# A cross-feature tower on eight cores: contraction from field 12 on, six banks for turned fields

## The diff under test

The contraction's sets are put between the turns of the last fields: V0 after field 12, V1 after field 14, V2 and later after field 15. Six banks hold turned fields; two of them are also the banks of the sums and of the projections, which wait until the fields in them are done. The waits for a bank stand at fields 6, 10 and 14 only. The products are dealt anew: VectorE has rows 1 to 7, 9 to 12, 15 and part of 14, GpSimd rows 8 and 13 and the rest of 14. The diagonal set is in the third chain. The projections are eight matmuls of 512 columns instead of 32 of 128. The DMA of the late weights waits for the first drained chain instead of the last gather.

```diff
--- before.py
+++ after.py
@@ -55,10 +55,9 @@

-POOL_SEGMENTS = [(8, 0, 8), (9, 0, 8), (12, 0, 4), (12, 4, 4), (12, 8, 3)]
-VEC_SEGMENTS = [(k, 0, k) for k in range(1, 8)] + [
-    (9, 8, 1), (10, 0, 3), (10, 3, 7), (11, 0, 1), (11, 1, 4), (11, 5, 6), (12, 11, 1), (13, 0, 5), (13, 5, 8),
-    (14, 0, 8), (14, 8, 6), (15, 0, 2), (15, 2, 4), (15, 6, 5), (15, 11, 4)]
+POOL_SEGMENTS = [(8, 0, 8), (13, 0, 8), (13, 8, 5), (14, 8, 3), (14, 11, 3)]
+VEC_SEGMENTS = [(k, 0, k) for k in (1, 2, 3, 4, 5, 6, 7, 9, 10, 11)] + [
+    (12, 0, 6), (12, 6, 6), (14, 0, 8), (15, 0, 2), (15, 2, 9), (15, 11, 4)]
 VEC_PAIRS = sum(n for _, _, n in VEC_SEGMENTS)
 POOL_PAIRS = sum(n for _, _, n in POOL_SEGMENTS)
 assert VEC_PAIRS + POOL_PAIRS == F * (F - 1) // 2
@@ -70,25 +69,29 @@
 V0, V1, V2, V3, V4, P0, MIX, DIAG, LAST_A, LAST_B = range(10)
 LOW, HIGH = 0, 1
 SETS = {
-    DIAG: (4, [("d", 0), ("d", 4), ("d", 8), ("d", 12)], LOW),
     V0: (4, [("v", 0), ("v", 4), ("v", 8), ("v", 12)], HIGH),
     V1: (4, [("v", 16), ("v", 20), ("v", 24), ("v", 28)], LOW),
     V2: (4, [("v", 32), ("v", 36), ("v", 40), ("v", 44)], HIGH),
     V3: (4, [("v", 48), ("v", 52), ("v", 56), ("v", 60)], LOW),
+    DIAG: (4, [("d", 0), ("d", 4), ("d", 8), ("d", 12)], LOW),
     P0: (4, [("p", 0), ("p", 4), ("p", 8), ("p", 12)], HIGH),
     V4: (4, [("v", 64), ("v", 68), ("v", 72), ("v", 76)], LOW),
     MIX: (4, [("p", 16), ("p", 20), ("v", 80), ("v", 84)], HIGH),
     LAST_A: (1, [("p", 24), ("p", 25), ("p", 26), ("v", 88)], LOW),
     LAST_B: (1, [("v", 89), ("v", 90), ("v", 91), ("v", 92)], HIGH),
 }
-SQUARES = [(0, 2), (2, 2), (4, 2), (6, 2), (8, 4), (12, 3), (15, 1)]
-
-CHAINS = [[V0, DIAG], [V1, V2], [V3, P0], [V4, MIX], [LAST_A, LAST_B]]
-DIAG_CHAIN = 0
+SQUARES = [(0, 2), (2, 2), (4, 2), (6, 2), (8, 4), (12, 4)]
+
+CHAINS = [[V0, V1], [V2, V3], [DIAG, P0], [V4, MIX], [LAST_A, LAST_B]]
+DIAG_CHAIN = 2
 CHAIN_BANK = [0, 1, 0, 1, 0]
 RELU_ORDER = [0, 1, 2, 3, 4]
 LAST_CHAIN = 4
-TB = 4
+TB = 6
+
+
+
+REUSE = {6: 10, 10: 14, 14: 16}


 def segments_before(segments, pairs):
@@ -174,8 +177,7 @@

         turn_bank = [ps(f"turn_bank{i}", [P, BANK]) for i in range(TB)]
         work_bank = [ps(f"work_bank{i}", [P, BANK]) for i in range(2)]
-        sum_bank = ps("sum_bank", [P, BANK])
-        proj_bank = ps("proj_bank", [P, BANK])
+        sum_bank, proj_bank = turn_bank[4:6]

         z_ps = [turn_bank[0][:, 0:O], turn_bank[1][:, 0:OV[0]]]
         zT_bank = turn_bank[2]
@@ -233,7 +235,7 @@
         @block.sync
         def _(sp):
             sp.dma_start(ids_sb[:, :], ids[:, :]).then_inc(ids_in, 16)
-            sp.wait_ge(gathered[F - 1], 16)
+            sp.wait_ge(work_drained, 1)
             sp.dma_start(late_sb[:, :], late[:, :]).then_inc(late_in, 16)
             sp.wait_ge(cleared, 1)
             sp.dma_start(mlp_a[DENSE_ROW:DENSE_ROW + O, :], dense_t[:, :]).then_inc(dense_in, 16)
@@ -302,21 +304,19 @@
                                        accum_out=z[:, Z_ACT[l] + i:Z_ACT[l] + i + 1]).then_inc(z_of_act, 1)

             act.dma_start(early_sb[:, :], early[:, :]).then_inc(early_in, 16)
-            for f in range(F - 1):
+            for f in range(F):
                 turn_copy(f)
                 if 4 <= f < 8:
                     square(f - 4)
-                if f == 12:
+                if f == 11:
                     square(4)
             square(5)
-            turn_copy(F - 1)
-            square(6)
             act.wait_ge(early_in, 16)
             relu_chain(0)
+            relu_chain(1)

             act.wait_ge(proj_filled, 1)
             act.activation(proj[:, :, :], proj_bank[:, :], ACT.Copy).then_inc(proj_copied, 1)
-            relu_chain(1)
             relu_chain(2)
             relu_chain(3)

@@ -358,11 +358,11 @@
         @block.tensor
         def _(pe):
             def turn(f):
+                if f in REUSE:
+
+                    pe.wait_ge(xt_ready, REUSE[f] - TB)
+                    pe.wait_ge(vec_done, max(segments_of_row(k) for k in range(REUSE[f] - TB)))
                 pe.wait_ge(gathered[f], 16)
-                if f >= TB:
-                    pe.wait_ge(xt_ready, f - TB + 1)
-                    if segments_of_row(f - TB):
-                        pe.wait_ge(vec_done, segments_of_row(f - TB))
                 for h in range(H):
                     last = pe.transpose(turn_bank[f % TB][:, P * h:P * h + P], X[:, f, P * h:P * h + P], ident)
                 last.then_inc(turned, 1)
@@ -396,6 +396,9 @@
             def add_chain(c):

                 pe.wait_ge(work_drained, RELU_ORDER.index(c) + 1)
+                if c == RELU_ORDER[0]:
+                    pe.wait_ge(xt_ready, F)
+                    pe.wait_ge(vec_done, segments_of_row(10))
                 first, final = c == RELU_ORDER[0], c == RELU_ORDER[-2]
                 for j in range(4):
                     last = pe.matmul(sum_bank[32 * j:32 * j + 32, 0:P], pick_diag if c == DIAG_CHAIN else pick_twice,
@@ -403,16 +406,15 @@
                 if final:
                     last.then_inc(chains_summed, 1)

-            def project(quarter):
-
-                pe.wait_ge(xt_ready, 4 * quarter + 4)
+            def project():
+
+                pe.wait_ge(xt_ready, F)
+                pe.wait_ge(vec_done, segments_of_row(11))
                 for h in range(H):
                     for j in range(4):
-                        last = pe.matmul(proj_bank[32 * j:32 * j + 32, P * quarter:P * quarter + P], WT[:, h, 48:80],
-                                         XT[:, 4 * quarter + j, P * h:P * h + P], start=(quarter == 0 and h == 0),
-                                         stop=(quarter == 3 and h == H - 1))
-                if quarter == 3:
-                    last.then_inc(proj_filled, 1)
+                        last = pe.matmul(proj_bank[32 * j:32 * j + 32, :], WT[:, h, 48:80],
+                                         XT[:, 4 * j:4 * j + 4, P * h:P * h + P], start=(h == 0), stop=(h == H - 1))
+                last.then_inc(proj_filled, 1)

             def turn_proj():
                 pe.wait_ge(proj_copied, 1)
@@ -460,19 +462,21 @@
                 return pe.matmul(hidden1_ps[c], weights[:, c, :], inputs[:, :], start=start, stop=not start)

             pe.wait_ge(early_in, 16)
-            for f in range(F):
+            for f in range(13):
                 turn(f)
             contract(V0)
+            turn(13)
+            turn(14)
+            contract(V1)
+            turn(15)
+            contract(V2)
+            contract(V3)
+            project()
+            add_chain(0)
             contract(DIAG)
-            contract(V1)
-            for quarter in range(4):
-                project(quarter)
-            contract(V2)
-            add_chain(0)
-            contract(V3)
-            turn_proj()
             contract(P0)
             add_chain(1)
+            turn_proj()
             contract(V4)
             contract(MIX)
             add_chain(2)
```

## The computation

```python
e = jnp.stack([tbl_f[ids[:, f]] for f in range(16)], axis=1)   # 1024 x 16 x 256
z = bs0 + einsum(Ws0, products of every pair of the 16 fields)  # layer 0, per embedding column
z = sum(relu(z), over the 256 columns)                          # 1024 x 16
# layers 1 and 2: the same, with z broadcast in place of the second factor
h = concatenate([z of the three layers, dense_ctx], axis=1)
h = maximum(h @ W_top1 + b_top1, 0); h = maximum(h @ W_top2 + b_top2, 0)
y = h @ W_top3
```

## Where the time went without the edit

| | before |
|---|---|
| time, median of 3 runs (us) | 67.84 (67.46 to 68.52) |
| time of the profiled execution (us) | 68.15 |
| its span, slowest core (us) | 66.3 |
| spans of the eight cores (us) | 64.8 to 66.3 |
| TensorE matmul busy (us) | 46.6 (70%) |
| VectorE busy (us) | 39.0 (59%) |
| ScalarE busy (us) | 23.7 (36%) |
| GpSimd busy (us) | 37.8 (57%) |
| granted TensorE clock, all 40 slices | 9 tenths or more of full speed |
| mean granted clock of the slowest core | 1.000 |

### Its profile

One profiled execution on the slowest core, in us unless ns is written; L12 is line 12 of the kernel. 1 busy time (PEld: TensorE's weight loads), 2 busy tenths in 40 slices (PEclk: granted clock), 3 DMA queues, 4 the chain that ended last, 5 costly groups with the idle time before them and its releaser, 6 DMA issues.

```text
span 66.3 us, 1025 instructions; the slowest of 8 cores (64.8 to 66.3 us)
## 1 busy us (share of the span) xinstructions
PE 46.6 (70%) x402; PEld 23.7 (36%) x402; DVE 39.0 (59%) x63; ACT 23.7 (36%) x61; POOL 37.8 (57%) x36
## 2 busy tenths in 40 slices
PE   0000384555475461999999999999949998999970
PEld 0000131321131130322228533243735555978930
DVE  1000024799986999999999920000059999952420
ACT  3400224377623353900040340040436754952320
POOL 1066886886886899999999990000019744800000
PEclk9999999999999999999999999999999999999999
DMA  0402433343443340287000000000000000000000
GB/s 0 123 0 79 101 126 89 91 133 91 86 128 101 79 126 32 45 312 292 10 0 0 0 0 0 10 0 0 0 0 5 0 0 5 10 0 0 0 0 0
DMA packets 1239, 3.44 MB, mean 52 GB/s; under 512 B 449, under 2 KB 594, under 8 KB 1106
## 3 DMA queue, kind: packets, MB, share of 16 engines
q0 software_dynamic: 768, 2.10, 11.9%
q1 hardware_dynamic: 322, 1.09, 4.7%
q10 hardware_dynamic: 144, 0.20, 1.1%
HBM read 3.38 MB, written 0.00 MB: 51 GB/s over the span
## 4 chain that ended last, share of the span: by engine, by line
PE 55%; DVE 24%; DMA 9%; issue 6%; POOL 2%; ACT 2%; ACTq 0%; DVEq 0%
PE work_bank L390 27%; DVE vec_pairs L534 22%; PE turn_bank L428 7%; PE sum_bank L428 5%; DMA X<-in_tbl,ids_sb 5%; DMA ids_sb<-in_ids 4%; PE proj_bank L411 3%; PE turn_bank L367 2%; POOL X L255 2%; PE work_bank L460 2%; PE proj_bank L501 1%; PE turn_bank L460 1%; PE turn_bank L501 1%; PE sum_bank L401 1%; PE proj_bank L420 1%
## 5 line engine op out<-in xcount | busy, mean ns | idle before, releaser
L534 DVE TENSOR_TENSOR vec_pairs<-turn_bank,XT 128x256 f32<-128x256 f32 (+7 forms) x22 | 26.9, 1279 | 10.6 <-ACT XT L283 8.3
L367 PE MATMUL turn_bank<-early_sb,X 128*128 128x128 f32 x32 | 10.9, 445 | 16.4 <-DMA X<-in_tbl,ids_sb 14.3
L255 POOL DMA_INDIRECT X<-in_tbl,ids_sb x16 | 15.4, 966 | 7.9 <-issue 4.6
L261 POOL TENSOR_TENSOR pool_pairs<-XT 128x2048 f32<-128x2048 f32 (+2 forms) x5 | 15.5, 3151 | 0.1
L390 PE MATMUL work_bank<-vec_pairs,early_sb 128*32 128x512 f32 (+1 forms) x108 | 14.0, 602 | 0.0
L248 POOL TENSOR_TENSOR X<-z,proj_pool 128x160 f32<-128x160 f32 (+4 forms) x9 | 6.2, 720 | 11.7 <-DVE z L544 9.6
L367 PEld LDWEIGHTS turn_bank<-early_sb,X 128*128 128x128 f32 x32 | 4.6, 204 | 22.3 <-DMA X<-in_tbl,ids_sb 12.7
L283 ACT ACTIVATE XT<-turn_bank 128x256 f32<-128x256 f32 x16 | 6.1, 382 | 15.4 <-PE turn_bank L367 13.2
L292 ACT ACTIVATE relued<-work_bank,early_sb 128x512 f32<-128x512 f32 x4 | 2.8, 688 | 13.3 <-PE work_bank L390 13.3
L300 ACT ACTIVATE X<-X,late_sb 128x256 f32<-128x256 f32 x11 | 5.5, 502 | 1.9 <-POOL X L248 1.9
L541 DVE TENSOR_SCALAR relued_last<-work_bank,early_sb 128x128 f32<-128x128 f32 x1 | 0.4, 353 | 9.5 <-PE work_bank L390 9.5
(11 more groups left out here) (59 smaller groups left out, 31.8 us busy)
## 6 DMA issues: line engine op xcount, KB each, us to landing
late_sb<-in_late SPq DMA_DIRECT2D x1, 1044.0 KB, 6.1
X<-in_tbl,ids_sb POOLq DMA_INDIRECT x16, 2.9
early_sb<-in_early ACTq DMA_DIRECT2D x1, 190.5 KB, 2.6
ids_sb<-in_ids SPq DMA_DIRECT2D x1, 8.0 KB, 2.8
mlp_a<-in_dense_t SPq DMA_DIRECT2D x1, 8.0 KB, 5.9
out_y<-y SPq DMA_DIRECT2D x1, 0.5 KB
```

The lines of the kernel that those rows point to most:

```text
L255: pool.indirect_dma_start(X[:, f, :], None, tables[f][:, :], bass.IndirectOffsetOnAxis(ap=ids_sb[:, f:f + 1], axis=0)).then_inc(gathered[f ...
L261: pool.tensor_tensor(pool_pairs[:, at:at + n, :], XT[:, k:k + 1, :].to_broadcast([P, n, HB]), XT[:, j:j + n, :], ALU.mult).then_inc(pool_d ...
L367: last = pe.transpose(turn_bank[f % TB][:, P * h:P * h + P], X[:, f, P * h:P * h + P], ident)
L534: vec.tensor_tensor(vec_pairs[:, at:at + n, :], turn_bank[k % TB][:, None, 0:HB].to_broadcast([P, n, HB]), XT[:, j:j + n, :], ALU.mult).th ...
```

## On the chip

| | before | after |
|---|---|---|
| time, median of 4 runs each (us) | 67.71 (67.46 to 68.52) | 63.84 (63.57 to 64.35) |
| time of the profiled execution (us) | 68.15 | 64.35 |
| its span, slowest core (us) | 66.3 | 62.6 |
| spans of the eight cores (us) | 64.8 to 66.3 | 61.0 to 62.6 |
| TensorE matmul busy (us) | 46.6 (70%) | 45.4 (73%) |

What follows compares the result with a forecast made beforehand. TensorE was taken to set the end: its gapless stretch starts 3.92 us earlier, less two turns of 0.7 to 1.4 us, leaving a gain of 2.5 to 3.2 us. Predicted time 64.8 us, range 64.0 to 66.4.

Steps and rivals of the forecast that it cites:

- the charge for the turns: In TensorE's gapless stretch: two more turns cost 0.7 us at the higher level, up to 1.4 at the lower.
- TensorE's slow stretch: TensorE's first work at 1.2 GHz, first set 3.64 us against 1.72 later; claimed to move forward and keep its size.
- the gapless stretch: TensorE's work without a gap from 26.68 to 48.01 us before the change; claimed to start 3.92 us earlier.
- the best case of the prediction's own sum: Upper end of the forecast gain, 2.5 to 3.2 us, from the earlier start less the two turns.
- The lower level of TensorE: At the contraction's start: TensorE begins at 1.2 GHz and reaches 2.4 GHz after some microseconds of unbroken work.
- The rival: In the early-fetch experiment: the weights' transfer slows V1 and sets up to 31 us; 64.4 to 64.8 us, no chance given.
- Starting at field 12, at 22.76 us: Contraction on TensorE: may begin once field 12 is turned, at 22.07 + 0.69 = 22.76 us.
- The supply: Inputs to TensorE arrive in time: VectorE's row 11 near 28.3 us, wanted near 30; last pair near 38.3, wanted near 43.
- The strongest way to the other side: TensorE's higher level comes no sooner than near 32.7 us; gain only some 1.3 us, 66.5 us; within 2% had chance 0.12.
- Behind the contraction: After the contraction's end: the work is unchanged, so the gain stays.

## Afterwards

### Why the direction was right and the size wrong

**The main cause.** The first contraction sets now run between the turns of the last four fields, in time in which TensorE had waited for gathers and for VectorE's bank. The first set started at 27.34 us and starts at 22.65, and the contraction ends at 44.25 us instead of 48.01. With this order put into the old kernel alone, 67.95 us became 65.06 (ratio 0.956); with this order alone taken out of the changed kernel, 66.33 (0.976); the whole change has 0.945.

**The step that failed** is the charge for the turns. The prediction moved TensorE's slow stretch forward at an unchanged size and then let the two turns in it (fields 13 and 14) cost 0.7 us at the higher level and up to 1.4 at the lower. That counts the lower level twice. If the slow stretch keeps its size, every piece of work added to the gapless stretch costs its fast length, wherever it falls. Over the eight cores of the profiles: the first set starts at 27.07 us on the mean before and at 22.40 after, 4.67 earlier. A set takes 1.72 us at 2.4 GHz and four transposes 0.59, as later ones on the same chains show. Against these, the first two sets of the kernel before (V0 and the diagonal set) took 2.20 us too long on the mean, and V0, the two turns and V1 take 2.07 too long after: between these two kernels the size was nearly kept, as assumed. Then 4.67 - 0.59 for the two turns - 0.37 for the third + 0.13 = 3.84 us, against 3.87 measured. The prediction's sum also missed 0.3 us on the last field's turn: it took 0.66 us as the first piece of the gapless stretch and takes 0.37 behind V1. With about 1.05 charged for two turns that cost 0.59, and 0.29 missed on the third, both errors point the same way and make up 0.75 of the 0.83 us by which the gain was forecast too small. That the range, which stopped at 64.0, missed 63.84 by only 0.16 us has little to do with the mechanism: its edge is 0.6 us below the best case of the prediction's own sum, a gain of 3.2 us.

**The lower level of TensorE** was read rightly from two sets of equal size, 3.64 and 1.72 us at a granted clock of 1.00. With filler transposes ahead of the first set that set took 1.86 us, on the die that ran undisturbed. The rival, that the 1 MB of late weights landing in the same microseconds slowed the sets, is refuted: with the fetch put back to its old place the set beside the transfer takes 1.86 us and the kernel 63.86. What each core pays for the lower level, the excess over the fast length, varies. The Trainium skill, "TensorE: Matmul & The Clock Gate", Part 1, says that an idle TensorE runs at 1.2 GHz until it has been busy for a while, and that how many matmuls are slow varies from run to run. The traces agree: the excess of V0 and DIAG was 1.45 to 2.78 us over the eight cores of one execution before. The prediction read it from one core, the slowest, where it was the largest; the slowest core is slow partly for that reason. The excess doesn't keep its size in every order either: with all 16 fields turned ahead of the first set, and everything else as in the changed kernel, the excess was 1.42 us on the mean of the eight cores, against 1.9 to 2.4 in the profiles of all other kernels here but the one with fillers.

**Starting at field 12, at 22.76 us**, was right: the first set starts at 22.65.

**The supply** was right in its sums: VectorE's row 11 and its last pair, GpSimd's products (15.6 us, ending at about 39.6) and the late weights were all in time, and no set of the changed kernel waits. But it was thought to need only enough pairs in sum. With the old dealing of the products and the new order, TensorE waited 2.07 and 0.67 us for VectorE's row 13 on two of eight cores, because ScalarE's copy of field 12 began at 27.01 and 26.68 us there (22.3 to 23.0 on the others) and VectorE had few products left that didn't need it. With rows 9 to 11 whole on VectorE, 30 products or some 8.5 us of work, it hardly matters. All that the changed kernel has beyond the order is worth 1.2 us (65.06 against 63.86 us on the same chip, the latter with the old fetch); these two waits put most of that down to the dealing, and the six banks and the later fetch were priced at nothing; the order with the new dealing alone was not run. Four banks instead of six cost nothing that can be measured (64.34 against 64.15 us).

**The strongest way to the other side**, that the higher level comes no earlier than near 32.7 us, didn't come about: the third and fourth set, from 29.80 us on, took 3.57 us together, as much as two later sets on the same chain do (3.43 and 3.57).

**Behind the contraction** nothing changed, as forecast: 18.3 us in either kernel.

### What to carry to other kernels

When the bottleneck engine idles ahead of its main stretch, look for work whose operands are ready by then and put it into the gaps; an earlier start of a gapless stretch comes through in full, less the fast length of what is moved into it. Put the excess of TensorE's slow stretch into the sum once, price everything else at the fast rate, and read the excess from all cores, not from the slowest; that it keeps its size is an assumption, which held within 0.13 us here and failed by 0.8 in the kernel with all fields turned first. Give the engine that supplies the bottleneck a stock of work that doesn't hang on the newest input, since one late copy on one core of eight sets the time of the chip.

### What the runs showed of the hardware that was not expected

ScalarE's copy of field 11 or 12 comes late on one or two cores in the profile of every kernel here; with the fillers of the next paragraph it was all four cores of one die. The timelines of TensorE and ScalarE on core 7 of the kernel before:

```profile
21.67 0.69 PE L367 MATMUL turn_bank<-early_sb,X 128*128 128x128 f32 x2 [0.71 <-DMA X<-in_tbl,ids_sb]
```

```profile
21.73 0.38 ACT L283 ACTIVATE XT<-turn_bank 128x256 f32<-128x256 f32 x1 [1.62 <-PE turn_bank L367]
26.81 0.39 ACT L283 ACTIVATE XT<-turn_bank 128x256 f32<-128x256 f32 x1 [4.70 <-remote]
```

TensorE's record of that turn starts at 21.67 us, and the copy follows 5.1 us later; on the cores without the delay it follows after 0.7. Core 5 shows the same idle time, 4.71 us, and so does core 1 of the kernel with the new order alone, 4.70. Whether the turn ended later than its record says, or ScalarE took up its wait late, the traces don't show, and nothing was tried on it. In the kernel before no set waits for it on either core, since the contraction starts only at about 26.8 us there.

With filler transposes on TensorE, meant as harmless, the cores of one die were delayed, to spans of 62.2 to 70.9 us, and none of the other, in six executions of six. There the late copies began earlier: on core 1 field 8 was turned at 16.57 us and copied at 24.03, and VectorE idled 6.80 us in one piece (7.07 on core 3). What delays the copies, and why on one die alone, is open.

On core 0 of that die TensorE then idled 3.62 us, and the granted clock fell from 1.00 to 0.50 as it resumed. Its next two sets, and the two stretches in which they lie (busy time of PE, PEld, DVE, ACT and POOL, then the granted clock, the DMA share and GB/s):

```profile
32.52 5.13 PE L391 MATMUL work_bank<-vec_pairs,early_sb 128*32 128x512 f32 x32 [3.62 <-DVE vec_pairs L541]
```

```profile
31.00:34.00 3.00, 1.48 (x8) 0.40 (x12) 3.00 (x2) 0.00 (x0) 3.00 (x2) 0.69 0.60 195
34.00:37.00 3.00, 3.00 (x24) 0.76 (x20) 3.00 (x3) 0.00 (x0) 3.00 (x2) 0.74 0.40 164
```

0.69 and 0.74 are means: microsecond by microsecond the clock is 1.00 up to 32 us, 0.50 from 33 to 35 and 1.00 again from 36 on. 0.50 is the lower level, 1.2 GHz, and the two sets took 37.48 - 32.52 = 4.96 us instead of 3.45. So a wait of TensorE in the middle of the contraction can cost its own length and a slow stretch behind it. The Trainium skill, "TensorE: Matmul & The Clock Gate", Part 1, describes a peak-current limit that takes a whole die to 13/16 of the clock once three of its cores run dense matmuls. That isn't what these rows show: core 0 is at 0.50, and the other three cores of its die read 1.00 in the same microseconds. At the start of the contraction the granted clock reads 1.00 while the first set takes twice its fast length, so a reading of 1.00 doesn't exclude the lower level.
